# The causal mask of the row maxima is added on VectorE, and three pieces of work are placed elsewhere

**Trace summary.** How to read it: one execution, slowest core, us unless ns; L and a number is a source line. 1 busy time by engine, 2 the same in 40 slices (tenths; PEclk the granted TensorE clock), 3 DMA queues, 4 the chain that set the end, 5 groups by cost and what they waited for, 6 DMA issues and landing times. The chain is left out here.

```text
span 1975.1 us, 29720 instructions
## 1 busy us (share of the span) xinstructions
PE 1752.3 (89%) x10292; PEld 1052.6 (53%) x10299; DVE 1008.6 (51%) x2638; ACT 889.1 (45%) x1684; POOL 787.5 (40%) x772
## 2 busy tenths in 40 slices
PE   5799999999837989468999999999955999999997
PEld 3456655665526877333344444443332666766675
DVE  4566666677455444218777777777520122122211
ACT  4476666665602222144777777766731111111110
POOL 3221567766615787522123124211123234333323
PEclk8899999999958999879999999999977999999999
DMA  6554565533307888544332433231132133333314
GB/s 153 164 179 128 164 168 154 171 108 111 116 32 188 175 170 170 88 124 146 98 118 85 127 118 102 89 114 61 51 98 92 25 84 87 81 81 86 71 31 132
DMA packets 210324, 223.98 MB, mean 113 GB/s; under 512 B 40048, under 2 KB 200818, under 8 KB 209511
## 3 DMA queue, kind: packets, MB, share of 16 engines
q1 hardware_dynamic: 176490, 177.54, 30.2%
q0 software_dynamic: 33408, 44.69, 11.9%
q10 hardware_dynamic: 288, 0.00, 0.0%
HBM read 156.14 MB, written 87.06 MB: 123 GB/s over the span
## 5 line engine op out<-in xcount | busy, mean ns | idle before, releaser
L991 DVE TENSOR_REDUCE nmx<-mxb 128x1 f32<-128x512 f32 (+2 forms) x866 | 502.4, 609 | 251.4 <-PE mxb L733 129.5
L828 ACT ACTIVATE pt<-stb 128x512 f32<-128x512 f32 x832 | 474.2, 600 | 248.8 <-PE stb L752 123.3
L730 PE MATMUL mxb<-kst,qst 96*128 96x512 bf16 (+2 forms) x986 | 317.2, 343 | 19.5 <-DVE nmx L991 15.8
L749 PE MATMUL stb<-qst,kst 99*128 99x512 bf16 (+4 forms) x1024 | 327.7, 343 | 7.3 <-DMA qst<-m3T 4.5
L765 PE MATMUL ob<-pt,va 128*32 128x512 f32 (+3 forms) x2048 | 218.7, 522 | 2.5 <-ACT pt L828 1.7
L749 PEld LDWEIGHTS stb<-qst,kst 102*128 102x128 bf16 (+1 forms) x1024 | 99.6, 99 | 214.8 <-ACT pt L828 131.6
L1348 POOL DMA_INDIRECT slots<-number,place x192 | 189.1, 985 | 58.6 <-issue 58.5
L1318 POOL TENSOR_TENSOR qk<-qk,parts 128x512 f32<-128x512 f32 x60 | 68.4, 1162 | 323.1 <-ACT qk L867 208.4
L1883 POOL DMA_INDIRECT x_after_l<-e_y,e_token x56 | 87.2, 1557 | 243.0 <-DVE e_y L1848 229.6
L730 PEld LDWEIGHTS mxb<-kst,qst 99*128 99x128 bf16 (+1 forms) x986 | 96.6, 98 | 119.8 <-DVE nmx L991 60.0
L1638 POOL DMA_INDIRECT x_after_l<-e_y,token x64 | 103.9, 1624 | 47.6 <-DMA x_after_l<-e_y,token 20.0
(11 more groups left out here) (274 smaller groups left out, 2938.7 us busy)
## 6 DMA issues: line engine op xcount, KB each, us to landing
kst<-qk_parts SPq DMA_DIRECT2D x384, 64.0 KB, 2.3
qst<-qk_parts SPq DMA_DIRECT2D x384, 64.0 KB, 2.3
qk_parts<-parts SPq DMA_DIRECT2D x14, 1536.0 KB, 6.5
rows<-rows SPq DMA_DIRECT2D x15, 1060.0 KB
crow<-in_ctx SPq DMA_DIRECT2D x16, 512.0 KB, 3.9
x_after_l<-xres SPq DMA_DIRECT2D x16, 512.0 KB, 3.3
e_gu_nat<-in_L_ffn_gate_up_proj SPq DMA_DIRECT2D x64, 128.0 KB
qst<-in_L_ffn_w SPq DMA_DIRECT2D x8, 1024.0 KB, 7.1
```

The source lines that it names most:

```text
L730: last = pe.matmul(out, qst[par][0:rows_used, h, qt * P:(qt + 1) * P], kst[par][0:rows_used, h, 0:nk], start=True, stop=not causal)
L749: last = pe.matmul(bank[:, to:to + S - q_from(kt)], kst[par][0:ROWS, h, kt * P:(kt + 1) * P], qst[par][0:ROWS, h, q_from(kt):S], start=Tru ...
L828: act.activation(pt[:, slot(b, u), q0:S], stb[no % N_ST][:, q0:S], ACT.Exp, scale=SCALE).then_inc(s["st_free"], 1)
L991: last = dve.tensor_reduce(nmx[:, qt, h:h + 1], got[:, at:at + k_to(qt)], AX.X, ALU.max, negate=True)
```

**Old kernel.**

| | us |
|---|---|
| median of 3 runs | 1976.51 (1975.58 to 1977.41) |
| the profiled execution, its own time | 1977.09 |
| the profiled execution, its span | 1975.1 |
| PE (TensorE matmul) busy | 1752.3 (89%) |
| DVE (VectorE) busy | 1008.6 (51%) |
| ACT (ScalarE) busy | 889.1 (45%) |
| POOL (GpSimd) busy | 787.5 (40%) |
| causal attention, steady part | about 100 to 500 |
| end of the causal attention, start of the first experts | about 510 to 610 |

**Task.**

```
x = x + tanh(g_xattn[0]) * xattn0(layernorm(x), ctx, ctx)
x = x + tanh(g_ffn[0])   * ffn0(layernorm(x))
x = x + tanh(g_xattn[1]) * xattn1(layernorm(x), ctx, ctx)
x = x + tanh(g_ffn[1])   * ffn1(layernorm(x))

xattn0:
  scores = einsum("bhqd,bhkd->bhqk", wq, wk) / sqrt(Dh)
  scores = where(tril, scores, finfo.min) + attention_mask
  att = softmax(scores);  out = einsum("bhqk,bhkd->bhqd", att, wv) @ Wp + bp
ffn0:
  topw, topi = top_k(softmax(x @ gate_weight.T), 8)
  buf[e, pos] = x;  h = silu(gate) * up;  eo = h @ down;  y = sum(topw * eo[topi])
```

**Modification.** In the first layer the triangle is no longer added by TensorE. The mask tile becomes 512 wide, and VectorE adds its last `k_to(qt)` columns and takes the maximum in one instruction for each (head, query tile), 64 for a batch; two heads' tiles that went through one reduction before are now taken one by one. The result isn't negated any more, so the first split does that. Batch 0's maxima are spread over all 64 steps of iteration -1 in both layers (they began at step 13), and the DMAs of batch 0's first half of shift rows are issued by ScalarE instead of SyncE. Batch 6's one-hots and lists move from steps 1 to 29 to steps 30 to 38, behind batch 7's second norm statistics; batch 7's go to steps 1 to 9. The lists use a score bank (`stb`) of their own instead of a work bank. In the first experts the first expert's rows are transposed behind its weights.

```diff
-    pool.affine_select(out=c.hide_max[:, :], ..., base=0, pattern=[[-1, P]], channel_multiplier=1)
+    pool.affine_select(out=c.hide_max[:, :], ..., base=S - P, pattern=[[-1, S]], channel_multiplier=1)
...
-    18: ("list", -2, 0, 0, 0), 20: ("list", -2, 0, 1, 0), 25: ("list", -2, 0, 2, 0), 28: ("list", -2, 0, 3, 0),
-ONE_HOT_AT = (1, 4, 6, 7, 9, 10, 12, 14, 19, 20, 21, 22, 23, 24, 25, 26)
+ONE_HOT_AT = {6: (30, 30, 31, 31, 32, 32, 33, 33, 34, 34, 35, 35, 36, 36, 37, 37),
+              7: (1, 1, 2, 2, 3, 3, 4, 4, 5, 5, 6, 6, 7, 7, 8, 8)}
+LIST_AT = {6: (32, 34, 36, 38), 7: (2, 4, 6, 8)}
+ENLIST_AT = {6: 38, 7: 9}
...
+        def filling(u):
+            share = STEPS - BEHIND
+            return range(share * u // STEPS, share * (u + 1) // STEPS)
...
# SyncE
-                if nxt == 0:
-                    shift(nxt, 0)
...
# TensorE, maxima(n, u)
                 for h, qt, at in MAX_BANKS[u]:
                     last = pe.matmul(out, qst[...], kst[...],
-                                     start=True, stop=not causal)
-                    if causal:
-                        last = pe.matmul(out[:, nk - P:nk], c.identb[:, :], c.hide_max[:, :], start=False, stop=True)
+                                     start=True, stop=True)
...
# TensorE and VectorE, the steps of an iteration
-                    if u >= BEHIND and nxt is not None:
+                    if u >= BEHIND and nxt:
                         maxima(nxt, u - BEHIND)
+                    if nxt == 0:
+                        for first_u in filling(u):
+                            maxima(0, first_u)
...
# ScalarE, shift_out(n, hf)
+                if n == 0 and hf == 0:
+                    act.wait_ge(evac["shift"], 1)
+                    for r in range(3):
+                        act.dma_start(qst[0][ROW_SHIFT + r:ROW_SHIFT + r + 1, 0:HALF, :],
+                                      m3T[0][HALF * r:HALF * (r + 1), :]).then_inc(s["shift_in0"], 16)
...
# VectorE, maxima(n, u)
-                (h, qt, _), *others = MAX_BANKS[u]
-                if others and others[0][1] == qt:
-                    last = dve.tensor_reduce(nmx[:, qt, h:h + 2], got[:, 0:2 * k_to(qt)].rearrange("p (h k) -> p h k", h=2),
-                                             AX.X, ALU.max, negate=True)
-                else:
-                    for h, qt, at in MAX_BANKS[u]:
+                for h, qt, at in MAX_BANKS[u]:
+                    if causal:
+                        last = dve.tensor_tensor_reduce(got[:, at:at + k_to(qt)], got[:, at:at + k_to(qt)], c.hide_max[:, S - k_to(qt):S],
+                                                        op0=ALU.add, op1=ALU.max, scale=1.0, scalar=HIDDEN, accum_out=nmx[:, qt, h:h + 1])
+                    else:
                         last = dve.tensor_reduce(nmx[:, qt, h:h + 1], got[:, at:at + k_to(qt)], AX.X, ALU.max, negate=True)
...
# the first experts, TensorE (VectorE's evac likewise)
             turn(0)
+            turn_rows(0)
```

More of the change, by code:

```diff
@@ L109, in constants @@
     c.hide_st = sb(c, ctx, "hide_st", [P, P], BF16)
-    c.hide_max = sb(c, ctx, "hide_max", [P, P], BF16)
+    c.hide_max = sb(c, ctx, "hide_max", [P, S], BF16)
     c.gates = sb(c, ctx, "gates", [P, 4])
@@ L198, in constants_gpsimd @@
     pool.affine_select(out=c.hide_max[:, :], in_=c.hide_max[:, :], compare_op=ALU.is_ge, fill=HIDDEN,
-                       base=0, pattern=[[-1, P]], channel_multiplier=1).then_inc(c.tables, 1)
+                       base=S - P, pattern=[[-1, S]], channel_multiplier=1).then_inc(c.tables, 1)
     pool.wait_ge(c.tables, 2)
@@ L626, in bank_free @@
                     pe.wait_ge(evac[before], value)
-                held[bank] = (kind, PER_ITEM[kind] * (b - LISTED if kind == "list" else b) + t + 1)
+                held[bank] = (kind, PER_ITEM[kind] * b + t + 1)
             def trip(kind, b, t, part):
@@ L699, in trip @@
                                                  start=i == NT and ii == 0, stop=ii == i - 1)
[L700 to L704, removed]
                 else:
@@ L711, in trip, with list_ @@
                     done.then_inc(full[kind], 1)
+            def list_(b, part):
+                n = b - LISTED
+                if part == 0:
+                    wait(pe, evac["list"], n)
+                    pe.wait_ge(s["st_free"], N_SCORE * B)
+                pe.wait_ge(s["lo_rdy"], 4 * n + part + 1)
+                for k in range(8):
+                    last = pe.matmul(stb[0][:, N_HI * part:N_HI * (part + 1)], lo1[part % 2][:, k, :], hv[part % 2][:, k, :],
+                                     start=k == 0, stop=k == 7)
+                last.then_inc(full["list"], 1)
             def maxima(n, u):
@@ L809, in _ @@
                             values(cur, (u - at) // 16, call)
+                    if layer == 0 and LISTED <= it - 2 < B and u in LIST_AT[it - 2]:
+                        list_(it - 2, LIST_AT[it - 2].index(u))
                     if u in TRIPS:
                         kind, k, t, part, _ = TRIPS[u]
-                        if item(it, k) is not None and (kind != "list" or layer == 0 and item(it, k) >= LISTED) and (kind not in FRONT or item(it, k) > 0):
+                        if item(it, k) is not None and (kind not in FRONT or item(it, k) > 0):
                             trip(kind, item(it, k), t, part)
@@ L1001, in shift_part @@
                     dve.wait_ge(link, at)
-                cast = dve.tensor_copy(m3[hf][:, :, r, :], nmx[:, :, heads])
+                if causal and r == 0:
+                    cast = dve.tensor_scalar(m3[hf][:, :, r, :], nmx[:, :, heads], -1.0, None, ALU.mult)
+                else:
+                    cast = dve.tensor_copy(m3[hf][:, :, r, :], nmx[:, :, heads])
                 if r == 2:
@@ L1007, in shift_part @@
                     dve.wait_ge(link, at + 1)
-                    dve.tensor_tensor(nmx[:, :, heads], nmx[:, :, heads], m3[hf][:, :, r, :], ALU.subtract).then_inc(link, 1)
+                    if causal and r == 0:
+                        dve.scalar_tensor_tensor(out=nmx[:, :, heads], in0=nmx[:, :, heads], scalar=-1.0, in1=m3[hf][:, :, r, :],
+                                                 op0=ALU.mult, op1=ALU.subtract).then_inc(link, 1)
+                    else:
+                        dve.tensor_tensor(nmx[:, :, heads], nmx[:, :, heads], m3[hf][:, :, r, :], ALU.subtract).then_inc(link, 1)
             def normalise(b, g):
@@ L1158, in enlist @@
             def enlist(b):
-                got = bank_of("list", 0)[:, 0:NT * N_HI].rearrange("p (t h) -> p t h", t=NT)
+                got = stb[0][:, 0:NT * N_HI].rearrange("p (t h) -> p t h", t=NT)
                 n = b - LISTED
@@ L1225, in _ @@
                         maxima(cur, u + STEPS - BEHIND)
-                    if u >= BEHIND and nxt is not None and u - BEHIND in MAX_BANKS:
+                    if u >= BEHIND and nxt and u - BEHIND in MAX_BANKS:
                         maxima(nxt, u - BEHIND)
+                    if nxt == 0:
+                        for first_u in filling(u):
+                            if first_u in MAX_BANKS:
+                                maxima(0, first_u)
                     if layer == 0 and done is not None and done >= LISTED:
-                        if u in ONE_HOT_AT:
-                            one_hot(done, ONE_HOT_AT.index(u) // 4, ONE_HOT_AT.index(u) % 4)
-                        if u == 29:
+                        for no, at in enumerate(ONE_HOT_AT[done]):
+                            if at == u:
+                                one_hot(done, no // 4, no % 4)
+                        if u == ENLIST_AT[done]:
                             enlist(done)
@@ L1468, in set_up, with turn_rows @@
                     last.then_inc(a.bv_out, 1)
-            def turn(e):
-                par = e % 2
+            def turn_rows(e):
                 pe.wait_ge(rows_in[e % N_ROW], 16 * TILES * (e // N_ROW + 1))
@@ L1478, in turn @@
                 last.then_inc(s["x_full"], 1)
+            def turn(e):
+                par = e % 2
+                if e > 0:
+                    turn_rows(e)
                 pe.wait_ge(weights_in[par], 80 * (e // 2 + 1))
@@ L1545, in _, with evac_rows @@
         def _(dve):
-            def evac(e):
+            def evac_rows(e):
                 dve.wait_ge(s["x_full"], e + 1)
@@ L1549, in evac @@
                 dve.tensor_copy(xT[e % 2][:, :, :].rearrange("p c s -> p (c s)"), x_b[:, :]).then_inc(s["x_evac"], 1)
+            def evac(e):
+                if e > 0:
+                    evac_rows(e)
                 dve.wait_ge(s["gu_full"], 2 * e + 2)
@@ L1613, in _ @@
             evac(0)
+            evac_rows(0)
             for e in range(E0):
```

**Predicted.** The prediction took TensorE to set the pace of the causal attention. From 1976.5 us it subtracted 19 us for the removed mask matmuls and 3 us for the placements, giving 1954 us, range 1936 to 1978.

**Effect.** The edit hardly moved the run time (-0.4%).

The changed kernel takes 1967.71 us (median of 9 runs, 1962.93 to 1971.23) against 1975.55 us (9 runs, 1971.98 to 1977.43) for the kernel before on the same chips: ratio 0.996, 95% interval 0.9949 to 0.9971. It is faster, by 7.8 us; 22 us were forecast. The profiled execution took 1966.63 us, its span is 1964.9 us.

The account below looks back on a forecast made before the run.

Parts of the forecast that it names:

- VectorE's bursts: Causal attention: with only two banks between the engines, norm and routing work on VectorE holds TensorE, giving back 10 us.
- the placements: Stage end: batch 6's one-hots moved, net 2 to 3 us; batch 0's shift rows and experts' transposes, perhaps 1 us.
- TensorE gets 0.06 us back for each mask matmul: Causal attention: the next matmul starts 0.06 us behind a mask matmul; 3.8 us a batch, about 29 us for eight.
- About a third of this is lost again, leaving 19 us: Causal attention: of about 29 us taken off TensorE, 10 us are given back and 19 us remain as gain.
- VectorE takes it: Causal attention: VectorE's norm and routing bursts hold TensorE through the two banks between them, giving back about 10 us.
- the 5 to 8 forecast: VectorE's extra work per batch, in us: 64 instructions for 56, each writing its maximum out at 0.05 to 0.1 us.
- the 51 from which the forecast judged VectorE's room: Causal attention: an iteration shrinks from about 51 to 47 us and holds 37 to 45 us of VectorE work.
- batch 0 moves little: Start of the attention: spreading batch 0's maxima moves little, since VectorE's rate sets that stretch.

**Why the prediction was wrong.**

Forecast were 1954 us, from 29 us of TensorE time given back, 10 us of it lost to VectorE's bursts, and 3 us from the placements; measured were 1967.7 us, a gain of 7.8 us and not of 22. The main cause is that far more than a third of the time taken off TensorE came back as waits, and that most of these waits were not VectorE's.

- **TensorE gets 0.06 us back for each mask matmul: right.** In batches 1 to 6 the time that its matmuls take without waits, worked out from the gaps between starts, fell from 270.4 to 247.0 us, 23.4 us for 384 matmuls, 0.061 us each. (What a gap has over the usual gap behind a matmul of that form is counted as a wait of the matmul that follows; excesses below about 0.02 us aren't counted.)
- **About a third of this is lost again, leaving 19 us: this term was mis-sized, and it is the main cause of the miss.** With the mask's move alone the kernel gained 12.2 us (ratio 0.9935, 0.9918 to 0.9952) of 0.06 x 512 = 30, so some 18 us came back. In batches 1 to 6 of that run TensorE's waits rose from 84.3 to 104.2 us, by 19.9 us. (Only the rise is a reading: 38 to 39 us of either sum are gaps that recur alike in every batch, around the matmuls of the values, and need not be waits.) By batch, of 3.9 us taken away each time: batches 1 and 2 gave back 1.0 and 1.4 us, batches 3 and 4 3.2 us each, batches 5 and 6 5.7 and 5.5 us, so that these two became longer.
- **VectorE takes it: wrong as the whole account.** With the mask left out altogether, so that VectorE kept its cheap reductions, the kernel took 1967.4 us, no less than the 1965.4 us with the mask on VectorE. The new instruction cost VectorE 3.1 us a batch and not the 5 to 8 forecast, and an iteration lasts 61.3 to 62.7 us in batches 1 to 4, not the 51 from which the forecast judged VectorE's room: it was busy 43.3 of 58.5 us in batch 1. Of the 19.9 us of new waits 6.7 us lie ahead of the matmuls of the maxima, where VectorE must free a bank (3.8 us without the masked instruction).
- **A loop through GpSimd was put at nothing.** The largest share, 8.5 of the 19.9 us, lies ahead of the transposes of the attention output, in the batches in which GpSimd scatters. GpSimd works one in-order list: behind the norm come 24 scatters at 1.27 us each, 30.6 us that no faster TensorE shortens, and only then a subtraction on which ScalarE waits, and behind ScalarE TensorE. Without scatters (batch 1) a batch gained 2.8 of 3.8 us, with them (batches 3 and 4) 0.7. With four scatters moved ahead of the norm, with and without the mask matmuls, the mask's move gained 1.4 us in batch 3. With the scatters spread so that the subtraction came on time, the stop at that transpose was gone, but two others opened. So the stop is shown to be GpSimd's; what it costs the kernel is not, since neither of these placements made the kernel with the mask moved faster (1965.9 and 1967.8 us against 1965.4).
- **The clock was put at nothing too.** In the four traces with the mask matmuls on TensorE, batches 1 to 6 ran at the full clock; in five of the six without them 3.4 to 10.2 us of these batches ran at the lower level. With the mask's move alone it was 6.8 us of batch 6, which took 53.1 us; at the full clock, in two kernels that differ from it only in the scatters, it took 50.8 and 50.9 us. That is some 2 us of the give-back in batch 6 alone. Why batches 5 and 6 hardly gain even at the full clock is open.
- **The placements are worth 3 us and batch 0 moves little: wrong in its parts.** Batch 0's maxima now begin at 45.7 instead of 53.6 us, since they no longer stand behind the projections of steps 0 to 12, and its scores begin 4.2 us earlier; with the mask's move alone they didn't (85.6 us, 85.0 before). In the traces batch 1 begins 9.0 us earlier than before, against 3.1 us with the mask's move alone. Yet of that nothing is left in the time: the changed kernel with its one bank put back took 1965.2 us, the mask's move alone 1965.4 us. The stretch from the first layer's last score to the second layer took 3.0 us more in the former's trace, but it varied by 7.6 us over ten traces, so the earlier shift rows, the one-hots and the experts' transposes can't be told from it.
- **One line of the diff wasn't seen.** The second transpose of the normalised output went to the bank that the k projection had filled one step earlier, in both layers. It waits for ScalarE's copy, up to 0.9 us each time; batches of the second layer grew from 70.1 to 71.3 us, 6 us in all, and those of the first by 1.8 us. On its own it made the kernel 2.2 us slower (1.0013, 1.0003 to 1.0023); put back in the changed kernel it left 1965.2 us. Some 3 of these 8 us are given back at the end of the second layer (526.5 and 527.1 us with this bank, 529.7 to 530.3 us in eight traces with the other), at a granted clock of 0.70 instead of 0.68. Where the rest went is open.

**What to carry to other kernels.**

When the busiest engine is relieved, don't look only at the engine that takes the work over. Look, for each engine with an in-order list, for a stretch without idle time whose length is fixed by something else (here GpSimd: 24 scatters, 30.6 us), and ask who waits at its end: of 3.8 us removed beside such a stretch all but 0.7 us were given back. And read every number of a step table in a diff: here one bank with a new neighbour cost 2.2 us, when the move that the change is named after gained 12.2.

**What the runs showed of the hardware.**

GpSimd can hold VectorE. Two VectorE instructions of 128x32 uint32 took 1.15 and 1.09 us instead of 0.17 and 0.19 us when GpSimd's two subtractions of 128x512 f32 (2.32 us for both) ran at the same time; each ended within 0.05 us behind the subtraction that it had met. VectorE's reductions of 512 columns of PSUM beside such subtractions kept their length (0.69 us, 0.68 elsewhere in the same trace). All ten traces show such a pair. With GpSimd's scatters placed so that its subtraction ran at the batch's begin, TensorE newly stopped for 1.6 us behind these two instructions in each of batches 3 to 5, against 2.2 us that the stop at the transpose of the attention output had lost. The Trainium skill's "SBUF — State Buffer", section "SBUF: two separate sides", describes a port pair that the two engines share, held for a whole instruction by whichever starts first; among VectorE's instructions it concerns those in a two-port mode or with two inputs in SBUF. The trace agrees in that the wait ends with the subtraction.

Little steps of the clock weigh as much as a wait: 3.4 us at the lower level in batch 3 of the changed kernel go with 62.9 us for it, while the same batch with the bank put back, at the full clock throughout, took 61.1 us. The bank's own part of these 1.8 us is about 0.4, by batch 4, which ran at the full clock in both (61.3 and 60.9 us).
